# Filler matmuls in two thin stretches of a four-layer cross-attention kernel, and two PSUM copies moved from ScalarE to VectorE

## The chip, the cores and the metric

One Trainium2 chip. The kernel runs on 8 cores, four to a die, and each core works on one of eight batches; the cores exchange nothing. The time is device microseconds of the slowest core. A core's span, from its first to its last instruction in the profile, is a little shorter than the time of the execution. Engines: TensorE (PE; PEld is its weight load), VectorE (DVE), ScalarE (ACT), GpSimd (POOL), SyncE (SP, which issues nearly all DMAs).

## What is computed

Four layers that are unlike each other run one behind the other on x of 128 x 256 float32 per batch; each takes the same context:

```python
# layer 0: non-local block without a softmax (attention is a plain product), folded batch norm
theta, phi, g = conv1x1(x), conv1x1(ctx), conv1x1(ctx)       # 64 channels each
x = x + bn(conv1x1(einsum(theta, phi, g) / N))
# layer 1: 16 heads of width 8 over 256 keys
q, k, v = Wq x + bq, Wk ctx + bk, Wv ctx + bv
p = softmax(q k / sqrt(8))       # then weighted mean and standard deviation of v under p,
x = norm(x) * std + mean         # with which the normalised x is scaled and shifted
# layer 2: layer norm, self attention, layer norm, cross attention (16 heads of 16), layer norm, MLP 256-1024-256 with gelu
# layer 3: layer norm, token shift, five low-rank mixes xk, xw, xv, xr, xg
xxx = tanh((xa + sx * maa_x) @ maa_w1)                       # 5 x 32 wide
xm  = xa + sx * (maa_stack + xxx @ maa_w2)
w   = exp(-exp(time_decay + tanh(xw @ td_w1) @ td_w2))
r, k, v, g = xr @ Wr.T, xk @ Wk.T, xv @ Wv.T, silu(xg @ Wg.T)
# a scan over 128 steps of 32 states of 8 x 8, a group norm, an output product and a gated MLP
```

## The kernel before, in words

Each engine has a program of its own, written out by hand in the order in which it runs; semaphores tie them together. TensorE works strictly in that order, and a wait in its program holds everything behind it. Nothing is planned or scheduled elsewhere.

`keep_warm(n, bank)` puts n matmuls of zeros into TensorE's program: 128 x 128 zeros in bfloat16 (`FILLER`, cleared by GpSimd at the start) against 256 columns of the same, with the result in a PSUM bank that nobody reads before it is written anew. All of them carry line L1015. They wait for nothing; only their place in the program says when they run.

*Layer 0.* TensorE runs 15 fillers (L1036), waits for the context, and computes phi and g (L1039) and the keys of layer 1 (L1041); then one filler. VectorE adds a row of biases to phi and g, once that row has landed, and TensorE multiplies the two (L1045). Then come the product of theta with x (L1048, behind the wait `kq_in` for their DMA), the product with the output weights (L1050), two fillers, and, behind ScalarE's copies of both (`th_ready`, `at_ready`), the product y (L1054). VectorE makes X1 of y, the input of layer 1. TensorE goes on with the values (L1057, behind the wait `vq_in`), a column of biases (L1060) and, behind `x1_ready`, the queries (L1063). VectorE splits queries and keys into bfloat16 parts, TensorE stacks them (L1023, L1030), and the scores of layer 1 begin (L1100).

*Layer 1.* Heads go in eight pairs m = 0 to 7. `scores(h)` (L1100) runs six heads ahead; VectorE takes the negated maximum of each row (L689); GpSimd splits the maxima of a pair into two bfloat16 parts (L384, L385; VectorE for pair 0). `maxima(m)` on TensorE (L1114, L1116) turns them into rows beside the queries of the pair, in PSUM, and counts up `nmt_mm`. One engine copies the result back into `QS` and counts up `nmt_act`; before the change that is always ScalarE:

```python
            def max_rows(m):
                act.wait_ge(nmt_mm, m + 1)
                s.activation(QS[:, m, :], half_row(m), ACT.Copy).then_inc(nmt_act, 1)
```

`shifted_scores(h)` (L1128) waits for it at the first head of a pair, and for the exponential two heads back; `maxima(m + 1)` waits for it too. ScalarE takes the exponentials (L497), and behind that of each even head h it copies the rows of pair h / 2 + 1. VectorE's loop over heads has the reduction, and between some heads small statistics; behind the last head it copies out the first weighted sums (L713).

*Layer 3.* Behind the first layer norm TensorE computes the low-rank tanh inputs (L1337, L1340), the five mixes (L1348, L1350) in the order w, v, k, r, g, the inner product of the decay (L1356, behind `mixed_wvk` from VectorE), the values' first half (L1362, behind `mixed_wvk` 2), the outer product of the decay (L1398), the keys' first half (L1362, behind `mixed_wvk` 3), and spreads the values over the states (L1368). VectorE makes the mixes one by one (L884, L889). The scan, the group norm and the output product (L1454) follow.

Of the kernel before, what the change touches and what calls it, by code (L numbers as in the profile page):

```python
# [26 lines left out]

WEIGHTED_AFTER = {6: [(0, 0)], 8: [(0, 1)], 10: [(1, 0)], 12: [(1, 1)], 13: [(2, 0)], 15: [(2, 1)]}
AHEAD = 6
G = 4  # L30
NG = H1 // G
FF = 4 * N
# [12 lines left out]
NPAIR = H1 // 2  # L45
# [42 lines left out]
def four_layers(nc, first, cols, rows, kv_mask, bits, enc, masks, wh, wo, w_ff1, w_ff2, w3, maa_w1, maa_w2, td_w1, td_w2,  # L88
                sel, gather, out):
    with ExitStack() as stack:  # L90
        def sb(name, shape, dt=F32):
            return stack.enter_context(nc.sbuf_tensor(name, shape, dt))

        def sem(name):
            return stack.enter_context(nc.semaphore(name))
# [28 lines left out]
        def part_of(name):  # L124
            o, n = FIRST[name]
            return fst[:, o:o + n]
# [4 lines left out]
        def cv(name, i=0, parts=P):  # L131
            o = COLS[name][0] + i
            return col[0:parts, o:o + 1]

        def rv(name):
# [25 lines left out]
        QS = sb("QS", [P, NPAIR, N], BF16)  # L161
# [97 lines left out]
        s_mm, s_max, nm_ready, nmt_mm, nmt_act, t_mm, t_exp, pv_mm, ot_ready = (  # L259
            sem(s) for s in ("s_mm", "s_max", "nm_ready", "nmt_mm", "nmt_act", "t_mm", "t_exp", "pv_mm", "ot_ready"))  # L260
# [42 lines left out]
        def pair(bank):  # L303

            return PS[:, bank, :].rearrange("p (k n) -> p k n", k=2)

        def half(bank, i):

            return PS[:, bank, i * N:(i + 1) * N].rearrange("p (e t) -> p e t", e=2)
# [4 lines left out]
        def half_row(m):  # L314

            return PS[:, 5, (m % 2) * N:(m % 2 + 1) * N]
# [5 lines left out]
        def _(sp):  # L322
# [4 lines left out]

            each = lambda x: x.unsqueeze(0).to_broadcast([G, G * D1, x.shape[-1]])
            half_bits = NPART * 2 * P
# [120 lines left out]
        def _(act):  # L450
# [5 lines left out]
            act.wait_ge(const_ready, 1)  # L456
            act.dma_start(MROW[0:P:32, :], kv_mask.partition_broadcast(G)).then_inc(mrow_in, 16)
            act.dma_start(row[0:1, P:NROW_A], rows[P:NROW_A].partition_broadcast(1)).then_inc(mrow_in, 16)
# [29 lines left out]
# [4 lines that stand above are left out]
# [3 lines left out]
            for h in range(H1):  # L495
                act.wait_ge(t_mm, h + 1)
                s.activation(PT[:, h, :, :], pair(3 + h % 2), ACT.Exp, scale=float(D1) ** -0.5).then_inc(t_exp, 1)  # L497
                if h % 2 == 0 and h // 2 + 1 < NPAIR:
                    max_rows(h // 2 + 1)
            for i, hs in enumerate(STAT_HEADS):  # L500
                act.wait_ge(mn_ready, i + 1)
# [123 lines left out]
        def _(dve):  # L625
            v = nc.vector

            def step(ins):
                link(dve, dve_chain, ins)
# [9 lines left out]
            dve.wait_ge(const_ready, 4)  # L639
            for f in range(G):  # L640
                v.memset(MSEL[32 * f:32 * f + 1, :, 0:1], 1.0).then_inc(const_ready, 1)
# [45 lines left out]
            for h in range(H1):  # L687
                dve.wait_ge(s_mm, h + 1)
                v.tensor_reduce(NMX[:, :, h], pair(h % 3), AX.X, ALU.max, negate=True).then_inc(s_max, 1)  # L689
                if h == 1:  # L690
                    dve.wait_ge(s_max, 2)
                    parts = NMP[:, 0, :, :].rearrange("p q (r n) -> p q r n", r=2)
                    step(v.tensor_copy(parts[:, :, :, 1], NMX[:, :, 0:2]))
                    v.tensor_tensor(parts[:, :, :, 2], NMX[:, :, 0:2], parts[:, :, :, 1], ALU.subtract).then_inc(nm_ready, 1)
                if h == 4:
                    f = 3
                    v.tensor_scalar(KS[:, 2 * f:2 * f + 2, :], pair(STACK_BANK[1][f]), cv("max_rows"), None, ALU.add).then_inc(ks_act, 1)
                if h == 6:
                    dve.wait_ge(xm_ready, 1)
                if h in (6, 8):  # L700
                    i, x = (h - 6) // 2, (MF, XM)[(h - 6) // 2]
                    v.bn_stats(MST[:, i, :], x[:, :]).then_inc(mom_ready, 1)
                if h in (10, 12):
                    i = (h - 10) // 2
                    dve.wait_ge(mom_ready, 2)
                    v.bn_aggr(MMV[:, i, :], MST[:, i, :]).then_inc(mom_ready, 1)
                if h == 14:
                    dve.wait_ge(mom_ready, 4)
                    v.scalar_tensor_tensor(out=MOM[:, 2:3], in0=MMV[:, 1, 0:1], scalar=MMV[:, 1, 0:1], in1=MMV[:, 1, 1:2],
                                           op0=ALU.mult, op1=ALU.add).then_inc(mom_ready, 1)  # L710
# [67 lines left out]
            def attention(a):  # L778
# [9 lines left out]
                def masked(k):  # L788
                    dve.wait_ge(sc_mm, 4 * a + k + 1)
                    v.scalar_tensor_tensor(out=SM[:, a, 4 * k:4 * k + 4, :], in0=PS[:, 4 * (k % 2):4 * (k % 2) + G, 0:C], scalar=float(D2) ** -0.5,  # L790
                                           in1=MASKS[:, a, :].unsqueeze(1).to_broadcast([P, 4, C]), op0=ALU.mult,
# [107 lines left out]
            def products(k):  # L899

                e, j0 = k // 2, G * (k % 2)
                dve.wait_ge(sp_mm, k + 1)
# [93 lines left out]
        def _(pe):  # L996
# [15 lines left out]
            def keep_warm(n, bank):  # L1012

                for _ in range(n):
                    mm(pair(bank)[:, 0, :].rearrange("p (r n) -> p r n", r=2), FILLER[:, :], FILLER[:, :].unsqueeze(1).to_broadcast([P, 2, P]),  # L1015
                       start=True, stop=True)
# [22 lines left out]
                last = mm(PS[:, 0, j * 128:(j + 1) * 128], CTX[:, j * 128:(j + 1) * 128], part_of("w_pg"), start=True, stop=True)  # L1039
            last.then_inc(pg_mm, 1)  # L1040
            mm(PS[:, 4, 0:N], part_of("wk"), CTX, start=True, stop=True).then_inc(k_mm, 1)  # L1041
            keep_warm(1, 7)
            pe.wait_ge(pg_ready, 1)
            for j in range(2):
                last = mm(PS[0:CI, 1, 0:CI], PG[:, j, CI:2 * CI], PG[:, j, 0:CI], start=(j == 0), stop=(j == 1))  # L1045
            last.then_inc(mt_mm, 1)
            pe.wait_ge(kq_in, 16)
            mm(PS[0:CI, 2, 0:N], part_of("theta"), X0, start=True, stop=True).then_inc(th_mm, 1)  # L1048
            pe.wait_ge(mt_ready, 1)
            mm(PS[0:CI, 1, CI:CI + 128], MT[:, :], part_of("ww")[0:CI], start=True, stop=True).then_inc(at_mm, 1)  # L1050
            keep_warm(2, 7)
            pe.wait_ge(th_ready, 1)
            pe.wait_ge(at_ready, 1)
            mm(PS[:, 5, 0:N], AT[:, :], TH[:, :], start=True, stop=True).then_inc(y_mm, 1)  # L1054
            pe.wait_ge(vq_in, 16)
            for j in range(2):
                last = mm(PS[:, 3, j * 128:(j + 1) * 128], CTX[:, j * 128:(j + 1) * 128], part_of("wv"), start=True, stop=True)  # L1057
# [1 line left out]
            pe.wait_ge(mrow_in, 32)  # L1059
            mm(PS[:, 3, N:N + 1], row[0:1, P:2 * P], ONES[:, 0:1], start=True, stop=True).then_inc(v_mm, 1)  # L1060

            pe.wait_ge(x1_ready, 1)
            mm(PS[:, 5, N:2 * N], part_of("wq"), X1[:, :], start=True, stop=True).then_inc(q_mm, 1)  # L1063
            pe.wait_ge(bits_in, 16)
# [101 lines left out]
            maxima(0)  # L1166
            for h in range(4, AHEAD):
                scores(h)
            pe.wait_ge(ks_act, 3)
            for h in range(H1):  # L1170
                shifted_scores(h)
                if h + AHEAD < H1:
                    scores(h + AHEAD)
                if h % 2 == 0 and h // 2 + 1 < NPAIR:
# [168 lines left out]
            for f in (MIX_W, MIX_V, MIX_K, MIX_R, MIX_G):  # L1343
                pe.wait_ge(tanh_ready, 2 if f == MIX_G else 1)
                for e in range(2):
                    to = half(MIX_BANK[f], 0)[:, e, :]
                    if f < 4:
                        last = mm(to, MW2[DM * f:DM * f + DM, e * P:(e + 1) * P], TX[DM * f:DM * f + DM, :], start=True, stop=True)  # L1348
                    else:
                        last = mm(to, MW2B[:, e * P:(e + 1) * P], TXB[:, :], start=True, stop=True)  # L1350
                last.then_inc(mix_mm, 1)
            weight3 = lambda n: lambda c, e: W3[:, c, n, e * P:(e + 1) * P]
            mixed = lambda f: lambda c: XMX[:, f, c, :]
            pe.wait_ge(mixed_wvk, 1)
            for c in range(2):
                last = mm(PS[0:DD, 0, 0:C], TW1[:, c, :], XMX[:, MIX_W, c, :], start=(c == 0), stop=(c == 1))  # L1356
            last.then_inc(tanh_mm, 1)

            def project_half(to, n, f, e):

                for c in range(2):
                    last = mm(to, W3[:, c, n, e * P:(e + 1) * P], XMX[:, f, c, :], start=(c == 0), stop=(c == 1))  # L1362
                return last
# [33 lines left out]
            for e in range(2):  # L1397
                last = mm(PS[:, 0, C + e * C:C + (e + 1) * C], TW2[:, e * P:(e + 1) * P], TD[:, :], start=True, stop=True)  # L1398
            last.then_inc(td2_mm, 1)
            pe.wait_ge(mixed_wvk, 3)  # L1400
            project_half(half(1, 0)[:, 0, :], 1, MIX_K, 0).then_inc(k3_mm, 1)
            pe.wait_ge(v3_ready, 1)
# [152 lines left out]
```

## Time and profile before

| | |
|---|---|
| three runs | 125.65, 126.36 (median), 126.85 us |
| the profiled execution | 126.41 us |
| span of its slowest core (core 0) | 124.6 us |
| spans of cores 0 to 7 | 124.6, 124.1, 120.3, 119.3, 120.5, 118.9, 124.0, 124.1 us |
| mean granted clock of cores 0 to 7 | 0.943, 0.943, 0.969, 0.986, 0.972, 0.983, 0.943, 0.943 |
| busy in core 0, of its span | TensorE 87%, VectorE 61%, ScalarE 53%, GpSimd 20% |

The granted clock is the share of TensorE's 2.4 GHz that the chip lets through: 1.00, or 0.50, which is 1.2 GHz. All times inside the kernel are microseconds from the core's own first instruction. Matmuls are pipelined and their ends are modelled: a group of them looks longer than the room it takes, and the distance from the start of one group to the start of the next is the better measure.

### The profile page before, as it was taken

The numbers are of one execution on the slowest core, as the hardware profiler recorded it, in microseconds if no ns is written. First come the engines' busy times: TensorE is split into PE (matmuls) and PEld (weight loads), VectorE is DVE, ScalarE is ACT, GpSimd is POOL, SyncE is SP. The second block draws the span as 40 slices with busy tenths as digits, with TensorE's granted clock in tenths as the row PEclk, the third lists the DMA queues.
The fourth block names the chain that finished last, engine by engine and source line by source line (L and its number), as shares of the span: only waits on it lengthen the run. The fifth ranks groups of instructions, "written<-read, shape, count | busy, mean of one in ns | idle before, by whom it ended". The sixth has DMA issues, their size and how long they took to land.

```text
span 124.6 us, 2408 instructions; the slowest of 8 cores (118.9 to 124.6 us)
## 1 busy us (share of the span) xinstructions
PE 108.1 (87%) x910; PEld 74.9 (60%) x910; DVE 76.2 (61%) x206; ACT 66.1 (53%) x184; POOL 24.4 (20%) x49
## 2 busy tenths in 40 slices
PE   7729998999999976979888889899896999999890
PEld 5513653555447665644665646698674899665580
DVE  4017347998457656997649994400739189953732
ACT  2202047788857417897555987575375622431460
POOL 3001100522581310800003400000007208400000
PEclk9975559999999999999999999999999599999998
DMA  3456899999983000000000000000000000000001
GB/s 92 79 162 106 245 347 296 304 335 318 327 330 153 17 0 0 5 0 0 0 5 0 0 0 5 0 0 0 0 5 0 0 3 5 5 0 0 0 0 42
DMA packets 4094, 9.93 MB, mean 80 GB/s; under 512 B 1041, under 2 KB 2674, under 8 KB 3698
## 3 DMA queue, kind: packets, MB, share of 16 engines
q1 hardware_dynamic: 4072, 9.77, 25.2%
q8 instruction: 7, 0.11, 0.4%
q14 instruction: 5, 0.04, 0.1%
q10 hardware_dynamic: 10, 0.00, 0.0%
HBM read 9.64 MB, written 0.13 MB: 78 GB/s over the span
## 4 chain that ended last, share of the span: by engine, by line
PE 61%; DVE 19%; ACT 8%; DMA 6%; issue 3%; POOL 1%; SPq 1%; DVEq 0%; POOLq 0%; ACTq 0%
PE PS L1015 7%; DMA fst<-in_first_dram 6%; ACT AREA L542 4%; PE PS L1128 4%; PE PS L1368 4%; PE PS L1142 4%; PE PS L1323 3%; PE PS L1329 3%; DVE XH L771 2%; DVE AREA L790 2%; PE PS L1003 2%; DVE NMX L802 2%; PE PS L1267 2%; PE PS L1304 2%; PE PS L1023 2%
## 5 line engine op out<-in xcount | busy, mean ns | idle before, releaser
L1015 PE MATMUL PS<-FILLER 128*128 128x256 bf16 x214 | 31.7, 287 | 1.6 <-POOL FILLER L367 0.9
L1015 PEld LDWEIGHTS PS<-FILLER 128*128 128x128 bf16 x214 | 20.4, 102 | 8.2 <-issue 2.2
L542 ACT ACTIVATE AREA<-AREA,NMX 128x128 f32<-128x128 f32 x32 | 12.3, 387 | 1.8 <-DVE NMX L802 1.8
L689 DVE TENSOR_REDUCE NMX<-PS 128x2 f32<-128x512 f32 x16 | 10.3, 682 | 1.0 <-PE PS L1100 0.9
L497 ACT ACTIVATE AREA<-PS 128x512 f32<-128x512 f32 x16 | 9.0, 596 | 2.4 <-PE PS L1128 2.0
L410 POOL TENSOR_TENSOR AREA<-AREA,FILL 128x512 f32<-128x512 f32 x4 | 5.0, 1276 | 20.8 <-DVE AREA L790 20.8
L1290 PE MATMUL PS<-IDENT,AREA 128*128 128x128 f32 x32 | 5.2, 285 | 1.8 <-ACT AREA L542 1.8
L790 DVE SCALAR_TENSOR_TENSOR AREA<-PS,MASKS 128x512 f32<-128x512 f32 x8 | 5.5, 686 | 1.6 <-PE PS L1249 1.6
L431 POOL TENSOR_TENSOR WORK<-WORK,SX 128x256 f32<-128x256 f32 x2 | 1.4, 725 | 24.4 <-ACT WORK L578 24.4
L542 ACT ACTIVATION_READ_ACCUMULATOR AREA<-AREA,NMX 128x1 f32 x32 | 6.0, 186 | 0.0
L525 ACT ACTIVATE LNX<-PS,col 128x128 f32<-128x128 f32 x5 | 2.3, 458 | 6.6 <-PE PS L1206 6.6
L1290 PEld LDWEIGHTS PS<-IDENT,AREA 128*128 128x128 f32 x32 | 3.4, 140 | 4.0 <-ACT AREA L542 4.0
L802 DVE TENSOR_REDUCE NMX<-AREA 128x4 f32<-128x512 f32 x8 | 5.5, 684 | 0.5 <-POOL AREA L410 0.5
L1128 PE MATMUL PS<-QS,KS 64*128 64x256 bf16 x32 | 5.5, 272 | 0.2 <-ACT QS L491 0.2
L1100 PE MATMUL PS<-KS,QS 64*128 64x256 bf16 x32 | 5.0, 271 | 0.3 <-ACT QS L483 0.2
L471 ACT ACTIVATE KS<-PS,col 128x512 bf16<-128x512 f32 x3 | 2.0, 691 | 6.2 <-PE PS L1030 6.2
L1249 PE MATMUL PS<-KT,QT 32*128 32x128 f32 x64 | 4.0, 320 | 1.1 <-ACT QT L531 0.9
L1142 PE MATMUL PS<-AREA,VV 128*32 128x256 f32 x64 | 4.9, 390 | 0.0
L1368 PE MATMUL PS<-V,SEL 128*128 128x127 f32 x32 | 4.9, 319 | 0.0
L1368 PEld LDWEIGHTS PS<-V,SEL 128*128 128x128 f32 x32 | 4.8, 239 | 0.0
L875 DVE COPY LNX<-ENC 128x2 f32<-128x2 f32 x2 | 0.2, 169 | 7.4 <-PE PS L1329 7.4
L914 DVE TENSOR_TENSOR_SCAN AREA<-WORK,PS 128x512 f32<-128x512 f32 (+1 forms) x5 | 4.8, 989 | 0.0
(275 smaller groups left out, 228.1 us busy)
## 6 DMA issues: line engine op xcount, KB each, us to landing
W<-in_w_ff_dram SPq DMA_DIRECT2D x2, 1024.0 KB, 14.1
W<-in_w_dram SPq DMA_DIRECT2D x1, 2048.0 KB, 17.6
WH<-in_wh_dram SPq DMA_DIRECT2D x2, 768.0 KB, 12.7
SEL<-in_sel_dram SPq DMA_DIRECT2D x1, 704.0 KB, 17.8
row<-in_rows_dram SPq DMA_DIRECT2D x1, 640.0 KB, 14.9
WO<-in_wo_dram SPq DMA_DIRECT2D x1, 512.0 KB, 13.7
BITS<-in_bits_dram SPq DMA_DIRECT2D x2, 192.0 KB
fst<-in_first_dram SPq DMA_DIRECT2D x1, 256.0 KB, 2.6
```

The costliest lines, as they stand in the source:

```text
L410: g.tensor_tensor(SM[:, a, hs, :], SM[:, a, hs, :], FILL[:, a, :].unsqueeze(1).to_broadcast([P, 4, C]), ALU.add).then_inc(sc_filled, 1)
L497: s.activation(PT[:, h, :, :], pair(3 + h % 2), ACT.Exp, scale=float(D1) ** -0.5).then_inc(t_exp, 1)
L542: last = s.activation(SM[:, a, h, :], SM[:, a, h, :], ACT.Exp, bias=NMX2[:, a, h:h + 1], accum_out=RS2[:, a, n:n + 1])
L689: v.tensor_reduce(NMX[:, :, h], pair(h % 3), AX.X, ALU.max, negate=True).then_inc(s_max, 1)
L790: v.scalar_tensor_tensor(out=SM[:, a, 4 * k:4 * k + 4, :], in0=PS[:, 4 * (k % 2):4 * (k % 2) + G, 0:C], scalar=float(D2) ** -0.5, in1=MASK ...
L802: v.tensor_reduce(NMX2[:, a, 4 * k:4 * k + 4], SM[:, a, 4 * k:4 * k + 4, :], AX.X, ALU.max, negate=True).then_inc(sc_nmax, 1)
L1015: mm(pair(bank)[:, 0, :].rearrange("p (r n) -> p r n", r=2), FILLER[:, :], FILLER[:, :].unsqueeze(1).to_broadcast([P, 2, P]), start=True, ...
L1100: last = mm(PS[:, h % 3, q * N:(q + 1) * N], QS[r:r + ROWS1, m, q * 128:(q + 1) * 128], KS[r:r + ROWS1, m, :], start=True, stop=True)
L1128: last = mm(PS[:, 3 + h % 2, k * N:(k + 1) * N], KS[r:r + ROWS1, m, k * 128:(k + 1) * 128], QS[r:r + ROWS1, m, :], start=True, stop=True)
L1142: last = mm(PS[32 * i:32 * i + 32, 6 + j % 2, (j // 2) * N:(j // 2 + 1) * N], VV[:, k, VC * h:VC * h + 32], PT[:, h, k, :], start=(k == 0) ...
L1290: last = tr(PS[:, bank, g * C:(g + 1) * C], SM[:, a, 4 * k + g, :], IDENT[:, :])
L1368: last = mm(quarter(SPREAD_BANK[k])[:, j, 1:C], SEL[:, 3 + G * (k % 2) + j, :], V3[:, k // 2, 0:C - 1], start=True, stop=True)
```

## The change

TensorE's program gets more fillers: nine instead of one behind the key product, four ahead of the theta product, three instead of two ahead of y, five behind y, two ahead of the query product; and in layer 3 seven behind the mixes, three behind the inner decay product, two behind the outer one. And in layer 1 the rows of maxima of pairs 3 and 6 are written back by VectorE, behind the reductions of heads 9 and 15, instead of ScalarE. All else is as it was.

```diff
+DVE_ROWS = (3, 6)
@@ ScalarE, loop over heads
-                if h % 2 == 0 and h // 2 + 1 < NPAIR:
+                if h % 2 == 0 and h // 2 + 1 < NPAIR and h // 2 + 1 not in DVE_ROWS:
                     max_rows(h // 2 + 1)
@@ VectorE, loop over heads, behind the reduction of head h
+                if (h - 3) // 2 in DVE_ROWS and h % 2:
+                    m = (h - 3) // 2
+                    dve.wait_ge(nmt_mm, m + 1)
+                    v.tensor_copy(QS[:, m, :], half_row(m)).then_inc(nmt_act, 1)
@@ TensorE, layer 0
             mm(PS[:, 4, 0:N], part_of("wk"), CTX, start=True, stop=True).then_inc(k_mm, 1)
-            keep_warm(1, 7)
+            keep_warm(9, 7)
             pe.wait_ge(pg_ready, 1)
...
             last.then_inc(mt_mm, 1)
+            keep_warm(4, 7)
             pe.wait_ge(kq_in, 16)
             mm(PS[0:CI, 2, 0:N], part_of("theta"), X0, start=True, stop=True).then_inc(th_mm, 1)
...
-            keep_warm(2, 7)
+            keep_warm(3, 7)
             pe.wait_ge(th_ready, 1)
             pe.wait_ge(at_ready, 1)
             mm(PS[:, 5, 0:N], AT[:, :], TH[:, :], start=True, stop=True).then_inc(y_mm, 1)
+            keep_warm(5, 7)
             pe.wait_ge(vq_in, 16)
...
+            keep_warm(2, 7)
             pe.wait_ge(x1_ready, 1)
             mm(PS[:, 5, N:2 * N], part_of("wq"), X1[:, :], start=True, stop=True).then_inc(q_mm, 1)
@@ TensorE, layer 3
                 last.then_inc(mix_mm, 1)
+            keep_warm(7, 2)
...
             last.then_inc(tanh_mm, 1)
+            keep_warm(3, 2)
...
             last.then_inc(td2_mm, 1)
+            keep_warm(2, 2)
             pe.wait_ge(mixed_wvk, 3)
```

## Rows read from the trace of the kernel before

**Rows 1.** Stretches of core 0: from:to, length, busy (instructions) per engine, granted clock

```profile
5.00:7.88 2.88, 0.88 (x7) 0.35 (x5) 0.42 (x1) 0.15 (x1) 0.00 (x0) 1.00 0.56 139
7.88:18.12 10.24, 8.98 (x59) 4.65 (x63) 5.12 (x16) 1.60 (x5) 1.47 (x3) 0.50 0.75 217
...
92.00:96.62 4.62, 3.60 (x37) 2.55 (x35) 3.25 (x9) 2.25 (x9) 2.27 (x3) 1.00 0.01 4
96.62:100.04 3.42, 3.22 (x15) 3.12 (x15) 0.62 (x4) 1.88 (x4) 0.79 (x1) 0.50 0.00 0
```

**Rows 2.** A stretch of core 5, the same view

```profile
5.00:14.00 9.00, 8.01 (x90) 4.33 (x89) 6.19 (x19) 2.54 (x7) 1.47 (x3) 1.00 0.87 221
```

**Rows 3.** A stretch of core 3, the same view

```profile
90.50:97.00 6.50, 5.90 (x46) 5.34 (x47) 4.89 (x13) 3.24 (x10) 2.98 (x4) 1.00 0.00 1
```

**Rows 4.** Timeline of TensorE, core 0, first stretch: start, length, operation [idle before it]

```profile
7.25 0.45 PE L1045 MATMUL PS<-PG 128*64 128x64 f32 x4 [1.82 <-DVE PG L648]
9.14 1.12 PE L1048 MATMUL PS<-fst 128*64 128x256 f32 x2 [1.44 <-DMA fst<-in_first_dram]
...
11.34 1.22 PE L1054 MATMUL PS<-TH,AT 64*128 64x256 f32 x2
12.49 1.22 PE L1057 MATMUL PS<-fst 128*128 128x128 f32 x4
...
14.15 1.22 PE L1063 MATMUL PS<-X,fst 128*128 128x256 f32 x2
...
19.38 0.29 PE L1100 MATMUL PS<-KS,QS 64*128 64x256 bf16 x2
```

**Rows 5.** Timeline of TensorE, core 5, the same operations

```profile
6.31 0.60 PE L1048 MATMUL PS<-fst 128*64 128x256 f32 x2
...
7.78 0.67 PE L1054 MATMUL PS<-TH,AT 64*128 64x256 f32 x2 [0.19 <-ACT AT L467]
8.91 0.71 PE L1057 MATMUL PS<-fst 128*128 128x128 f32 x4 [0.46 <-DMA fst<-in_first_dram]
...
9.86 0.70 PE L1063 MATMUL PS<-X,fst 128*128 128x256 f32 x2
10.50 0.51 PE L1023 MATMUL PS<-KP,BITS 32*128 32x256 bf16 x12
...
13.54 0.40 PE L1100 MATMUL PS<-KS,QS 64*128 64x256 bf16 x4
```

**Rows 6.** Chain that ended last, core 0: start, length, link

```profile
89.54 1.64 PE PS L1015 x15
```

**Rows 7.** Timeline of core 0, VectorE making X1

```profile
12.67 0.48 DVE L675 SCALAR_TENSOR_TENSOR X<-PS,bn,X0S 128x256 f32<-128x256 f32 x1 [0.75 <-PE PS L1054]
```

**Rows 8.** Timeline of TensorE, core 0, second stretch

```profile
94.40 0.65 PE L1356 MATMUL PS<-WORK,TW 128*64 128x128 f32 x4 [0.69 <-DVE WORK L889]
95.37 0.71 PE L1362 MATMUL PS<-WORK,W 128*128 128x128 f32 x4 [0.33 <-DVE WORK L889]
...
96.93 1.22 PE L1362 MATMUL PS<-WORK,W 128*128 128x128 f32 x4 [0.20 <-DVE WORK L889]
...
113.82 1.13 PE L1454 MATMUL PS<-W,AREA 128*128 128x256 f32 x4 [0.25 <-DVE AREA L960]
```

**Rows 9.** Timeline of TensorE, core 3, the first and last of these

```profile
90.57 0.65 PE L1356 MATMUL PS<-WORK,TW 128*64 128x128 f32 x4 [0.69 <-DVE WORK L889]
...
108.53 1.13 PE L1454 MATMUL PS<-W,AREA 128*128 128x256 f32 x4 [0.25 <-DVE AREA L960]
```

**Rows 10.** Timeline of core 0, layer 1, around pairs 3 and 6

```profile
27.12 1.27 DVE L689 TENSOR_REDUCE NMX<-PS 128x2 f32<-128x512 f32 x2
...
27.53 0.38 ACT L491 ACTIVATE QS<-PS 128x256 bf16<-128x256 f32 x1
...
32.22 0.41 DVE L713 COPY OT<-PS 128x256 f32<-128x256 f32 x1
...
32.37 0.39 ACT L491 ACTIVATE QS<-PS 128x256 bf16<-128x256 f32 x1
```

## The prediction

> **What bounds the kernel now.** I read the table of cores first. All eight run the same program, the time is that of the slowest, and they fall into two kinds: cores 0, 1, 6 and 7 took 124.0 to 124.6 us at a mean granted clock of 0.943, cores 2 to 5 took 118.9 to 120.5 us at 0.969 to 0.986. The 4 us between the kinds go with the clock of TensorE, so the next view is the table of stretches, and there the column of the granted clock. In core 0 it is 0.50 (1.2 GHz) in two spells, of 10.24 us and 3.42 us [rows 1]; 1 - 0.5 x 13.66 / 124.6 = 0.945 is nearly its whole mean of 0.943, so elsewhere it is 1.00 (2.4 GHz). The third view is TensorE's timeline, for what the engine did ahead of each fall. Ahead of the first it was busy 0.88 us of 2.88; it stood still for 1.82 us until VectorE had added a row of biases that was waiting for its DMA, and after the clock's fall at 7.88 was still waiting, 1.44 us in all, for theta and x [rows 1, 4]. Core 5 does the same work with hardly a pause (8.01 us busy of 9.00) and keeps 1.00 throughout [rows 2]. Ahead of the second fall there is no long pause. TensorE is busy 3.60 us of 4.62, between small float32 products that wait for VectorE [rows 1]. Core 3, in the same work, was busy 5.90 us of 6.50 and kept 1.00 [rows 3]; so this stretch lies on the edge.
>
> At half clock TensorE itself is the bound in both spells: its products stand behind one another, and in the first spell VectorE and ScalarE wait for them. In the long middle between them the clock is full, and the change touches only two operations there.
>
> **The change, part by part.** It adds no DMA and moves none, and SyncE's queue is as before. GpSimd issues the same instructions.
>
> *Price of a filler.* Fifteen in a row at full clock take 1.64 us, 0.109 us each [rows 6]. At half clock I estimate twice that, 0.22 us. The first stretch gets 8 + 4 + 1 + 5 + 2 = 20 more, the second 7 + 3 + 2 = 12.
>
> *First stretch, core 0, if the clock stays at 1.00.* I go from product to product, and take the spacing at full clock from core 5 [rows 4, 5].
> - The eight more behind the key product: 8 x 0.109 = 0.87 us in a pause of 1.82 us. Cost 0.
> - The four ahead of the theta product: 0.44 us in a pause of 1.44 us. Cost 0, and that product starts at 9.14 as before, for its DMA decides.
> - Theta product (L1048) to y product (L1054): 11.34 - 9.14 = 2.20 us before, 7.78 - 6.31 = 1.47 at full clock. Gain 0.73. The third filler here (one more) lies beside ScalarE's copies, for which TensorE still stood idle in core 5. Cost 0.
> - y product to value product (L1057): 12.49 - 11.34 = 1.15 us before. In core 5 this step waited for a DMA, so I can't take its spacing. I take the query product instead, which has as many passes and columns: 10.50 - 9.86 = 0.64 us from its start to the next work, less than 0.71, its whole duration [rows 5]. With five fillers on the path, 0.64 + 0.55 = 1.19 us. Loss 0.04.
> - Value product to query product (L1063): 14.15 - 12.49 = 1.66 us before, 9.86 - 8.91 = 0.95 at full clock, and two fillers, 0.22: 1.17. Gain 0.49.
> - Query product to first scores (L1100): 19.38 - 14.15 = 5.23 us before, 13.54 - 9.86 = 3.68 at full clock. Gain 1.55.
>
> The sum is 0.73 - 0.04 + 0.49 + 1.55 = 2.73 us. What is late next? The query product would start at 9.14 + 1.47 + 1.19 + 0.95 + 0.22 = 12.97. It needs X1, for which VectorE was idle 0.75 us ahead of 12.67, so X1 can be done by 11.92 + 0.48 = 12.40 [rows 7]. That holds by 0.57 us; without this cover the gain shrinks by what X1 is late.
>
> The cores that don't lose the clock there pay for the fillers instead, as they have less pause to hide them. If none of the 20 were hidden, core 5 would lose 20 x 0.109 = 2.18 us: 118.9 + 2.2 = 121.1 before any gain in the second stretch, which it needs as well. Less the 1.46 us of the next paragraph that is 119.6, under what is left for core 0 (below). It doesn't become the slowest.
>
> *Second stretch.* From the decay product (L1356) to the output product (L1454) core 0 takes 113.82 - 94.40 = 19.42 us, with the spell; core 3, without it, 108.53 - 90.57 = 17.96 [rows 8, 9]. Gain 1.46. The fillers lie in pauses of 0.69, 0.33 and 0.20 us [rows 8]; 0.76, 0.33 and 0.22 us of them are at most 0.07, 0.00 and 0.02 us too long. Cost 0 to 0.09, I take 0.05, since the pauses are counted from modelled ends.
>
> *Why I expect the clock to hold.* Ahead of the first fall core 0 had 0.88 us of work in 2.88; 8 fillers put 0.87 us into this. Ahead of the second, 12 fillers put 1.3 us into stretches where a core with slightly denser work already kept it [rows 1, 3].
>
> A rule speaks against the second half of this. The Trainium skill, TensorE: Matmul & The Clock Gate, section "Why this matters for your kernels", ties a loss of throughput in mid-kernel to a long pause of TensorE between bursts of matmuls. By that rule there is nothing to fill at 92 to 96 us; the trace disagrees, for the clock fell there without one, the longest pause shown being 0.69 us [rows 8]. By the rule the second spell would stay, and that is the first rival.
>
> *The two rows of maxima.* ScalarE issues two copies fewer, VectorE two more, 0.41 us each by its copy of the same source shape [rows 10]. Each comes with a wait for TensorE's matmuls of that pair (nmt_mm), behind which stand VectorE's reductions of the next heads, and for those wait TensorE's scores three heads on and GpSimd's splitting of the next pair but one.
> - Pair 3: ScalarE waited for the same semaphore and began at 27.53, so it is up before VectorE has done head 9, which it begins at 27.12. Two reductions take 1.27 us, so the copy starts 0.6 to 0.7 us behind 27.12 and ends at 28.13 to 28.23. ScalarE ended at 27.91: TensorE's next shifted scores (head 6) get their row 0.22 to 0.32 us later. ScalarE gains nothing, as its next exponential waits for TensorE.
> - Pair 6: the copy takes the slot of VectorE's copy at 32.22 and ends at 32.63; if the semaphore came only when ScalarE began, 32.78. ScalarE ended at 32.76. Between -0.13 and +0.02.
> - VectorE's later work moves by up to 0.41 us, which reaches TensorE only where it has no slack.
>
> From -0.13 to +0.43 in all; I take +0.15, half of the delay of pair 3, since part of it meets waits that TensorE has anyway.
>
> *Sum.* The profiled execution took 126.41 us, of which 124.6 us are the span of core 0 and 1.8 us lie around it. 124.6 - 2.73 - 1.46 + 0.05 + 0.15 = 120.6, and with the 1.8 us, **122.4 us**. The profiled execution is within 0.05 us of the median of the three runs, 126.36, so the forecast stands against that as it is.
>
> **Rivals.**
> - *The second spell stays* (the fillers stand there, but the clock asks for something else). For it: pauses alone don't explain the fall. Against: core 3. 122.4 + 1.46 = 123.9 us.
> - *The first spell is put off, not removed*: the waits for DMAs leave the fillers islands, and the clock falls two or three us later, from the value product on. Price 0.49 + 1.55 and two fillers at twice the price, 0.22: 2.26. 124.7 us. One core of four is enough, as the slowest counts.
> - *VectorE becomes the bound at 27 to 33 us*: its two copies come whole onto the path, 0.82 instead of 0.15. 123.1 us. Against it: by 32 us it had no more reductions waiting.
> - *The other side: the clock falls at 7.88 as before, and fillers stand on the path at half clock.* Then five, two and one of them, 8 x 0.22 = 1.76 us, are added to a spell that is no shorter. It decides if in any of cores 0, 1, 6, 7 the granted clock is 0.50 where the y product runs. With the second spell gone too, 126.4 + 1.8 - 1.3 (1.46 less the 0.2 for the second fillers and the copies) = 126.9 us; with it there, 126.4 + 1.8 + 0.2 = 128.4 us. This is also the case that the fillers don't act on the clock at all. For it: the half clock lasted 10.24 us although TensorE was busy 8.98 us of them [rows 1]. Against: core 5 does the same work and never lost it [rows 2].
>
> **How the numbers follow.** My forecast 70%; second spell stays 7%; first put off 8%; VectorE 3%; cold fillers 126.9 us 6%; cold fillers 128.4 us 6%. The predicted time is 122.4 us. Its own range is 121.4 to 123.3: the bounds of the two copies (-0.3, +0.3), and the landing of DMAs, by which the three runs differ (-0.7, +0.5). To leave out no more than 2 in 10 it has to reach the first two rivals: 121.3 to 124.7 us. About 1% is what a measurement of this kernel can tell from no change, 125.1 to 127.6 us. Faster: 70 + 7 + 8 + 3 = 88%. Same: 6%. Slower: 6%.
>
> **What would show it.** Right: cores 0, 1, 6, 7 at a mean clock near 1, first scores of core 0 near 16.6 us, 18.0 us from the decay product to the output product, spans of all cores within 2.5 us of each other, and core 5 or 4 slower in its first 14 us than before. Wrong: a row of 0.50 between 8 and 18 us in any core, or between 92 and 101; a first product of the scores in core 0 later than 17.5 us; a pause of TensorE ahead of the scores of heads 6 or 12 that ends with VectorE's copy and is over 0.4 us. What would make it wrong without any of these is DMAs that land later than they did here.

## The result, and the profile after

| | before | after |
|---|---|---|
| median of four runs | 126.15 us (125.65 to 126.85) | 122.09 us (121.81 to 122.48) |
| ratio | | 0.968, 95% interval 0.961 to 0.975 |
| the profiled execution | 126.41 us | 122.48 us |
| span of its slowest core | 124.6 us (core 0) | 120.7 us (core 4) |

The ratios here and below leave out executions in which one half of the chip ran at a lower clock and took over 1% longer than the other, or which took over 1.5% longer than the fastest of the same kernel; as `path_only` and `nine_only` lose the clock in single cores themselves, that leaves one and two of five there, and for these the times themselves are told.

The table of cores comes first, as before: span, and mean granted clock of TensorE.

```profile
core 0: 118.0 us, clock 1.000
core 1: 119.4 us, clock 1.000
core 2: 118.7 us, clock 0.996
core 3: 118.8 us, clock 1.000
core 4: 120.7 us, clock 1.000
core 5: 119.3 us, clock 1.000
core 6: 119.2 us, clock 1.000
core 7: 119.3 us, clock 0.997
```

Before, four cores stood at 0.943. Now none is under 0.996, in this execution and in the three others. The spans lie within 2.7 us of each other (5.7 before). The slowest core is another one, so core 4 is read from here on. Its stretches (columns as in [rows 1]: length, busy time of TensorE, its weight loads, VectorE, ScalarE and GpSimd, granted clock, then the DMA engines' share and GB/s):

```profile
5.00:7.88 2.88, 2.06 (x13) 1.33 (x13) 0.72 (x2) 0.00 (x0) 0.00 (x0) 1.00 0.58 147
7.88:18.12 10.24, 8.80 (x102) 5.12 (x103) 6.45 (x19) 3.34 (x8) 1.35 (x3) 1.00 0.76 220
90.50:97.00 6.50, 6.50 (x62) 5.46 (x58) 4.55 (x12) 3.56 (x10) 3.06 (x4) 1.00 0.00 0
```

The 10.24 us at 0.50 of [rows 1] are at 1.00, and the same stretch holds 102 matmuls in place of 59, added fillers among them. TensorE's timeline of core 4 answers to [rows 4]:

```profile
5.81 1.19 PE L1020 MATMUL PS<-FILLER 128*128 128x256 bf16 x9
7.82 0.45 PE L1050 MATMUL PS<-PG 128*64 128x64 f32 x4 [0.82 <-DVE PG L649]
8.20 0.61 PE L1020 MATMUL PS<-FILLER 128*128 128x256 bf16 x4
9.18 0.65 PE L1054 MATMUL PS<-fst 128*64 128x256 f32 x2 [0.36 <-DMA fst<-in_first_dram]
...
10.70 0.67 PE L1060 MATMUL PS<-TH,AT 64*128 64x256 f32 x2
11.29 0.72 PE L1020 MATMUL PS<-FILLER 128*128 128x256 bf16 x5
11.85 0.61 PE L1064 MATMUL PS<-fst 128*128 128x128 f32 x4
...
12.70 0.39 PE L1020 MATMUL PS<-FILLER 128*128 128x256 bf16 x2
12.93 0.60 PE L1071 MATMUL PS<-X,fst 128*128 128x256 f32 x2
...
15.45 0.83 PE L1028 MATMUL PS<-QP,BITS 32*128 32x256 bf16 x24 [0.50 <-DMA BITS<-in_bits_dram]
...
16.85 0.40 PE L1108 MATMUL PS<-KS,QS 64*128 64x256 bf16 x4
```

The pauses of 1.82 and 1.44 us are down to 0.82 and 0.36; the theta product starts at 9.18, where core 0 had it at 9.14; the first scores come at 16.85 in place of 19.38. One wait is new: half of the bits, with which the queries are stacked, landed at 15.4 us. The second stretch, against [rows 8, 9]:

```profile
91.20 0.94 PE L1020 MATMUL PS<-FILLER 128*128 128x256 bf16 x7
92.07 0.65 PE L1365 MATMUL PS<-WORK,TW 128*64 128x128 f32 x4
92.65 0.50 PE L1020 MATMUL PS<-FILLER 128*128 128x256 bf16 x3
92.99 0.66 PE L1372 MATMUL PS<-WORK,W 128*128 128x128 f32 x4
...
109.92 1.13 PE L1465 MATMUL PS<-W,AREA 128*128 128x256 f32 x4 [0.25 <-DVE AREA L965]
```

From the decay product to the output product are 109.92 - 92.07 = 17.85 us (19.42 in core 0 before, 17.96 in core 3), and all eight cores have 17.84 or 17.85. Then the two rows of maxima, against [rows 10]:

```profile
25.01 0.39 PE L1136 MATMUL PS<-QS,KS 64*128 64x256 bf16 x2
...
25.18 0.41 DVE L699 CAST QS<-PS 128x256 bf16<-128x256 f32 x1
...
25.43 1.31 ACT L498 ACTIVATE AREA<-PS 128x512 f32<-128x512 f32 x2 [0.38 <-PE PS L1136]
...
25.74 0.38 PE L1136 MATMUL PS<-QS,KS 64*128 64x256 bf16 x2
...
29.90 0.41 DVE L699 CAST QS<-PS 128x256 bf16<-128x256 f32 x1
...
30.30 0.54 PE L1136 MATMUL PS<-QS,KS 64*128 64x256 bf16 x4
```

At pair 3 the shifted scores of two heads lie 25.74 - 25.01 = 0.73 us apart (0.52 before, at 27.54 and 28.06 in core 0): 0.21 us later. The 0.38 us for which ScalarE is idle lie ahead of the first of the two; there it had made the copy before, 0.38 us long [rows 10]. At pair 6 the next step comes 0.12 us sooner.

Put together as distances on TensorE, core 0 before and core 4 after: first scores 19.38 to 16.85, -2.53 us; from there to the turned heads of layer 1 (the first product of its weighted sums `OT` with the identity) 16.69 to 16.78, +0.09; to the decay product 58.33 to 58.44, +0.11; to the output product 19.42 to 17.85, -1.57; to the end 10.77 both times. The sum is -3.90 us, the difference of the spans (124.59 to 120.69).

### The profile page after: what moved, and what is told of

Read it like the earlier page. It is cut to its first block, busy times and chain, and to the rows that moved or that the text cites. A ratio compares the mean times of both kernels' runs of the same rounds, so it can differ in the third digit from the quotient of the medians.

```text
span 120.7 us, 2472 instructions; the slowest of 8 cores (118.0 to 120.7 us)
## 1 busy us (share of the span) xinstructions
PE 106.8 (89%) x942; PEld 74.9 (62%) x942; DVE 76.8 (64%) x208; ACT 65.5 (54%) x182; POOL 24.3 (20%) x49
## 3 DMA queue, kind: packets, MB, share of 16 engines
HBM read 9.64 MB, written 0.13 MB: 81 GB/s over the span
## 4 chain that ended last, share of the span: by engine, by line
PE 57%; DVE 16%; DMA 9%; ACT 8%; issue 3%; SPq 2%; POOL 1%; DVEq 0%; POOLq 0%; ACTq 0%
DMA BITS<-in_bits_dram 9%; PE PS L1020 8%; ACT AREA L543 4%; PE PS L1136 4%; PE PS L1150 4%; PE PS L1331 3%; PE PS L1378 3%; PE PS L1337 3%; DVE XH L776 2%; DVE AREA L795 2%; PE PS L1008 2%; DVE NMX L807 2%; PE PS L1275 2%; PE PS L1312 2%; PE PS L1108 2%
## 5 line engine op out<-in xcount | busy, mean ns | idle before, releaser
L1020 PE MATMUL PS<-FILLER 128*128 128x256 bf16 x246 | 35.7, 283 | 1.6 <-POOL FILLER L368 0.9
L1020 PEld LDWEIGHTS PS<-FILLER 128*128 128x128 bf16 x246 | 23.1, 101 | 9.2 <-issue 2.8
L1257 PEld LDWEIGHTS PS<-KT,QT 32*128 32x128 f32 x64 | 2.6, 183 | 2.7 <-issue 2.5
L1136 PEld LDWEIGHTS PS<-QS,KS 64*128 64x128 bf16 x32 | 1.8, 94 | 3.8 <-ACT AREA L498 1.8
```

Source lines behind the costliest of these rows:

```text
L1136: last = mm(PS[:, 3 + h % 2, k * N:(k + 1) * N], KS[r:r + ROWS1, m, k * 128:(k + 1) * 128], QS[r:r + ROWS1, m, :], start=True, stop=True)
L1257: last = mm(PS[:, 4 * (t % 2) + g, 0:C], QT[32 * g:32 * g + 32, a, t, :], KT[32 * g:32 * g + 32, a, t // 2, :], start=True, stop=True)
```

## The experiments

Diffs are against the changed kernel. Two theories stood at first. The one of the prediction: the gain is the clock, and the fillers hold it because TensorE works denser. The rival: the gain comes from elsewhere (order, the VectorE copies, a filler that merely occupies the engine).

### The first stretch alone

```diff
-DVE_ROWS = (3, 6)
+DVE_ROWS = ()
-            keep_warm(7, 2)
...
-            keep_warm(3, 2)
...
-            keep_warm(2, 2)
```

> Only the 20 fillers of the first stretch, no others, ScalarE writes all rows of maxima. If the fillers act through the granted clock alone, the two stretches add up: the first spell of 0.50 is gone in all cores, the second one (3.4 us) stays in most, the product y to the first scores takes 5.7 us as with the whole change, decay product to output product 19.4 to 19.6 us where the spell is, and the time is 126.2 - 2.7 = 123.5 us (122.9 to 124.1). Rival, that each stretch alone gets next to nothing because the slowest core has another reason: 125.5 us or more.

Measured: 123.18 us, ratio to the kernel before 0.977 (0.962 to 0.992). The steps of the first stretch were those of the changed kernel in all eight cores (1.52 us from theta to y, 1.15 to the values, 1.08 to the queries, 3.50 to the first scores), and in the profile no core lost the clock there. The second spell was left in two cores only, 0 and 1, with 19.58 us from the decay product to the output product; that it stays in most was wrong (before, it was in six). Why fillers some 80 us earlier make it rarer wasn't tried. Core 0 is the slowest:

```profile
92.00:100.00 8.00, 7.80 (x54) 7.49 (x53) 4.81 (x9) 3.10 (x8) 1.94 (x4) 0.79 0.01 2
```

### The second stretch alone

The rest of the first stretch is as before too.

```diff
-DVE_ROWS = (3, 6)
+DVE_ROWS = ()
-            keep_warm(9, 7)
+            keep_warm(1, 7)
```

> Only the 12 fillers of the second stretch. Clock theory: the first spell stays in the late cores (10.2 us at 0.50), the second is gone in all, decay to output product 17.8 to 18.0 us in every core, time 126.2 - 1.46 = 124.7 us (124.2 to 125.3). Rival, that no long pause means nothing to fill: 126.2 us and the second spell still there.

Measured: 124.79 us, ratio 0.993 (0.986 to 1.001). All eight cores took 17.85 us from the decay product to the output product. Six still lost the clock in the first stretch, core 0 among them:

```profile
92.00:100.00 8.00, 8.00 (x77) 6.96 (x78) 5.79 (x15) 4.12 (x12) 3.06 (x4) 1.00 0.01 3
8.00:18.00 10.00, 10.00 (x79) 5.40 (x79) 5.12 (x16) 2.22 (x5) 1.42 (x3) 0.52 0.98 286
```

So each group of fillers keeps the clock in its own stretch; the first also made the second spell rarer. The two gains, against this chip's 125.93 us, are 2.75 and 1.14 us, together 3.9. By the time alone the second can't be told from no change, as its interval reaches 1.001; that it is there is read from the 17.85 us.

### The rows of maxima alone

Every other added filler is left out as well.

```diff
-            keep_warm(9, 7)
+            keep_warm(1, 7)
```

> Only VectorE's write-back of pairs 3 and 6, no filler. Expected from the trace of the change: first scores to the first turned heads 16.78 us instead of 16.69 in every core, +0.09 us, the two spells as before, and a time that can't be told from before (125.7 to 126.8 us). Rival, that VectorE's copies pay elsewhere, by freeing ScalarE: that distance under 16.69 us.

Measured: 126.23 us, ratio 1.006 (1.000 to 1.011). From the first scores to the turned heads 16.77 to 16.81 us in most cores, 16.69 before. Both spells are there. By the trace this part of the change costs 0.1 us and gains nothing; the time is too coarse to show it.

### The same fillers with one row of weights

Same places, same number and same columns, but the added fillers contract over one partition and not over 128; so for all 32 of them.

```diff
-            def keep_warm(n, bank):
+            def keep_warm(n, bank, ks=slice(0, P)):
-    mm(..., FILLER[:, :], FILLER[:, :].unsqueeze(1).to_broadcast([P, 2, P]), ...)
+    mm(..., FILLER[ks, :], FILLER[ks, :].unsqueeze(1).to_broadcast([ks.stop - ks.start, 2, P]), ...)
-            keep_warm(4, 7)
+            keep_warm(4, 7, slice(96, 97))
```

> The whole change, but the 32 added fillers multiply one row (of the 128 partitions) instead of 128, with as many columns and the same place in the program. They take TensorE the same time. If what helps is that TensorE is occupied and goes on without a restart, the time stays at 122.1 us (121.5 to 122.8). If they act through the clock and the clock follows the work in the array and not the occupation, the granted clock falls again in the first stretch in the late cores and in the second stretch in most, fillers stand on the path at half clock, and the time is 126.5 to 128.5 us.

Measured: 128.92 us, ratio 1.023 (1.012 to 1.034). In the profile the clock fell in the first stretch in seven cores, in the second in four, where most were expected. Over its four executions 31 cores of 32 had a mean clock under 0.99. Core 1 in this kernel, ahead of its fall and in it:

```profile
7.00:10.54 3.54, 3.54 (x22) 1.92 (x22) 2.35 (x8) 0.63 (x2) 0.21 (x1) 1.00 0.74 193
10.54:17.36 6.82, 6.82 (x74) 3.24 (x71) 2.84 (x8) 2.16 (x4) 0.90 (x2) 0.50 0.90 255
```

Core 4 of the changed kernel in the same stretches:

```profile
7.00:10.54 3.54, 2.35 (x16) 1.21 (x15) 1.56 (x6) 0.83 (x3) 0.57 (x1) 1.00 0.56 154
10.54:17.36 6.82, 5.99 (x84) 3.75 (x83) 4.55 (x14) 1.75 (x5) 0.61 (x1) 1.00 0.84 241
```

By the profile's busy time TensorE worked *more* ahead of the fall (3.54 us of 3.54 against 2.35), at full clock in both, and lost the clock. That the fillers only occupy the engine is rejected: what they do in the array counts. It also shows the prediction's rival with the other sign at work: with the clock lost, the five fillers on the path bring the step from y to the values to 2.3 us (1.15 before), and the kernel is slower than before.

### Which fillers are needed, and what do they cost

Four kernels on one chip, with the changed kernel itself among them.

> The changed kernel itself, beside the three that follow, on their chip. Both theories: a ratio of 0.968 to the kernel before, some 122 us, granted clock near 1.00 in every core, 3.50 us from the query product to the first scores.

Measured: 121.93 us (121.77 to 122.02), ratio 0.967 (0.962 to 0.972), as expected; lowest clock of any core in five executions 0.996.

```diff
-DVE_ROWS = (3, 6)
+DVE_ROWS = (6,)
-            keep_warm(3, 7)
+            keep_warm(2, 7)
...
-            keep_warm(5, 7)
...
-            keep_warm(2, 7)
             pe.wait_ge(x1_ready, 1)
```

> The changed kernel without the added fillers that stand on the path in the first stretch (one of three ahead of the y product, the five ahead of the value product, the two ahead of the query product), and with VectorE writing back the row of pair 6 alone. The nine and the four fillers in the pauses and all of the second stretch stay. Theory A, the fillers in the two pauses keep the clock and the rest only cost time: the clock stays at 1.00, the y product to the value product takes 0.63 us in place of 1.15, the value product to the query product 0.95 in place of 1.08, and first scores to the turned heads 16.57 in place of 16.78, so 0.05 + 0.52 + 0.13 + 0.21 = 0.9 us less than the changed kernel, some 121.2. Theory B, the fillers on the path are needed too: the clock falls at or behind the value product, the query product to the first scores takes up to 5.2 us in place of 3.50, and the kernel takes 123 to 124 us.

Measured: 121.84 us (121.49 to 122.57), ratio 0.967 (0.961 to 0.972): no faster than the changed kernel. The clock kept 1.00 in the first stretch of all cores in the profile; in one of five executions one core lost it (0.969). The steps came out as expected but for the third filler: y to the values 0.60, values to queries 0.95, first scores to turned heads 16.57; theta to y stayed at 1.52, and the queries to the first scores took 0.11 longer (3.61), since behind the two fillers the query product itself had taken 0.53 and not 0.63 to the next work. A core without waits is 0.8 us faster, and the median span over five executions fell from 119.55 to 118.7 us. The slowest core did not follow. Core 0 in the profile:

```profile
12.33 0.70 PE L1069 MATMUL PS<-X,fst 128*128 128x256 f32 x2 [0.30 <-DVE X L676]
...
14.99 0.83 PE L1028 MATMUL PS<-QP,BITS 32*128 32x256 bf16 x24 [0.54 <-DMA BITS<-in_bits_dram]
...
16.39 0.40 PE L1106 MATMUL PS<-KS,QS 64*128 64x256 bf16 x4
```

Its scores wait for the bits, 16.39 - 14.94 = 1.45 us behind their landing, as in core 4 above (16.85 - 15.40 = 1.45). A core with late bits gains nothing from a shorter path ahead of them. So theory A is right on the clock in four executions of five, and wrong on the time.

```diff
-            keep_warm(9, 7)
+            keep_warm(1, 7)
...
-            keep_warm(4, 7)
             pe.wait_ge(kq_in, 16)
```

> The changed kernel with the key product's one filler as before and none ahead of the theta product, so the two pauses are empty as before; the fillers on the path, the second stretch and the rows of maxima stay. Theory A: the clock falls ahead of the theta product as it did before in the cores whose DMAs land late, the fillers on the path run at half clock, and the first stretch takes about 1.2 us longer than before in these (the y product to the value product 2.3 us in place of 1.15); with the second spell gone, 126 us. Theory B: the fillers on the path keep the clock or bring it back early, the query product to the first scores takes about 3.5 us, and the kernel takes 122 to 123 us.

Measured: 124.91 us (124.20 to 126.99). In the profile cores 2, 3, 6 and 7 lost the clock between 8.3 and 9.8 us, the four in which the product of phi and g started latest (7.32 to 7.73 us; 5.48 to 6.62 in the others). Core 6, where the fillers on the path ran at half clock:

```profile
8.32 1.11 PE L1053 MATMUL PS<-fst 128*64 128x256 f32 x2 [0.55 <-DMA fst<-in_first_dram]
...
10.73 1.22 PE L1059 MATMUL PS<-TH,AT 64*128 64x256 f32 x2
11.88 1.25 PE L1020 MATMUL PS<-FILLER 128*128 128x256 bf16 x5
12.92 1.06 PE L1063 MATMUL PS<-fst 128*128 128x128 f32 x4
...
18.49 0.39 PE L1107 MATMUL PS<-KS,QS 64*128 64x256 bf16 x4
```

Five cold fillers cost 2.19 - 1.15 = 1.04 us, as expected by theory A. But the spell lasted 6.8 us and not 10.24, so the first scores came at 18.49 and the kernel fell between the two forecasts. Why the spell was shorter wasn't tried; the kernel before has one of 6.82 us too (core 4, from 9.64 us), so the added fillers need not be the reason.

```diff
-DVE_ROWS = (3, 6)
+DVE_ROWS = (6,)
-            keep_warm(4, 7)
             pe.wait_ge(kq_in, 16)
```

Those on the path are left out as in `trimmed`.

> As the second kernel of this call, but without the four fillers ahead of the theta product too: of the first stretch only the nine behind the key product are left. Theory A1, the stretch ahead of the first fall (5 to 8 us) is what has to be filled: the clock stays at 1.00, and the time is that of the second kernel, some 121.2 us. Theory A2, both pauses have to be filled: in the cores that wait more than a microsecond for theta and x the granted clock is 0.50 from about there, the query product to the first scores takes 5.2 us in them, and the kernel takes 124 to 125 us.

Measured: 123.01 us (121.18 to 123.43). The profiled execution was the fastest, at 1.00 in the first stretch throughout; in three of the five, 123.0 to 123.4 us, some core stood at 0.972. Theory A1 is right in the profiled execution; in the others some core lost the clock, as A2 has it. That late DMAs decide it is likely but not shown, as those executions were not profiled. Cores under 0.99 were found in four of five executions here, in one of five with the four fillers added, in none of 14 of the changed kernel with those on the path too (the four of the result, five here, five with the later loads held back, below). Fillers on the path thus seem to pay for safety more than for speed, though one execution of five is little to go by.

### Holding back the later loads

What makes the bits late? SyncE issues the encoder's tile and the projections of layer 2 right behind them.

```diff
             sp.dma_start(IDENT[:, :], masks[:, 2, :]).then_inc(ident_in, 16)
+            sp.wait_ge(vq_in, 16)
             sp.dma_start(ENC[:, :, :], enc).then_inc(enc_in, 16)
```

> The kernel without the path fillers (the row of pair 6 alone, nine and four fillers in the pauses), in which SyncE also waits for the block of weights with the value's before it issues the encoder's tile and all later loads. In its profile the scores of the slowest core followed 1.45 us behind the second half of the bits, which landed at 14.94 us there and at 12 to 13 us in most other cores. Theory C, the loads issued behind the bits, of all the cores, take bandwidth from them: the bits land by 12.9 us in every core, the slowest core is within 0.7 us of the median one, and the kernel takes 121.0 us. Theory D, the bits are late for another reason: they land at 14 us or later in some core as before, and the time stays at 121.8 us, or rises if a held load (the encoder's tile, the projections of the cross attention) comes late.

Measured: 120.97 us (120.80 to 121.30), ratio 0.961 (0.954 to 0.967). The bits landed between 11.2 and 12.1 us in all eight cores (11.2 to 14.9 without the hold), and no core waits for them. The slowest core, 4, was another case: it waited 0.48 us for the block of weights with the value's, lost the clock for 3.4 us behind it, and took 119.5 us, 0.9 us over the median core (theory C had 0.7). Core 0 again:

```profile
12.02 0.51 PE L1029 MATMUL PS<-KP,BITS 32*128 32x256 bf16 x12
...
13.61 0.84 PE L1029 MATMUL PS<-QP,BITS 32*128 32x256 bf16 x24
...
15.00 0.40 PE L1107 MATMUL PS<-KS,QS 64*128 64x256 bf16 x4
```

The 0.9 us that the shorter path lost to the DMA are there now; the held loads were waited for nowhere. On the landing and the time theory C holds. The 121.84 us of `trimmed` are of another chip, but the changed kernel took 121.93 us there and 121.91 with the hold here. Whether they take the bandwidth on the core's own 16 DMA engines or among the cores, this doesn't tell.

> The changed kernel with the same hold in SyncE's queue. Its slowest core was 0.5 us behind the median one in the profiles so far. Theory C: the bits land by 12.9 us in every core, so no core waits for them, and the kernel takes 121.5 us. Theory D: 122.0 us as without the hold.

Measured: 121.91 us (121.35 to 122.00), ratio 0.966 (0.959 to 0.973). The bits came at 11.6 to 12.6 us, as expected, but the time stayed: here the slowest cores, 0 and 4, were late from the start (theta product at 9.05 and 9.12), and waited for no bits. So here theory D has the time right. On this chip every run of the shorter kernel was faster than every run of this one. Of all the kernels here `trimmed_hold` is the fastest, 4.0% under the kernel before.

### Parts of the second stretch

```diff
-            keep_warm(3, 2)
...
-            keep_warm(2, 2)
             pe.wait_ge(mixed_wvk, 3)
```

> The changed kernel with the seven fillers of the second stretch and without its three and its two. The seven stand in the longest pause ahead of the second fall (0.69 us before). Theory P, it is the longest pause that costs the clock: the clock stays at 1.00, 17.85 us from the decay product to the output product in every core, 122.0 us. Theory Q, it is how densely TensorE works over the whole stretch: the second spell comes back in some cores (19.4 us between these products), 123.0 to 123.5 us.

Measured: 122.04 us, ratio 0.968 (0.961 to 0.976); 17.84 or 17.85 us between the two products in every core.

```diff
-            keep_warm(7, 2)
```

> The changed kernel without the seven fillers of the second stretch, with its three and its two. The longest pause, 0.69 us, is empty as before. Theory P: the second spell is back in about half of the cores, as before, and the kernel takes 123.5 us. Theory Q: five fillers in the last microseconds ahead of the fall put 0.5 us of work there; the spell is gone or rarer, between 122.0 and 123.5 us. Both: the decay product comes 0.1 us earlier, as the seven no longer stand ahead of it.

Measured: 122.03 us, ratio 0.966 (0.958 to 0.975); the profiled execution is not in the ratio and took 124.51 us, for core 1 (below). The decay product came 58.29 to 58.33 us behind the turned heads and not 58.44, and the output product 17.95 to 17.97 behind it: what the seven delay they give back. The spell was in no core, though the longest pause is as in [rows 8, 9]. Core 3:

```profile
90.47 0.65 PE L1364 MATMUL PS<-WORK,TW 128*64 128x128 f32 x4 [0.69 <-DVE WORK L894]
91.06 0.50 PE L1020 MATMUL PS<-FILLER 128*128 128x256 bf16 x3
91.45 0.71 PE L1371 MATMUL PS<-WORK,W 128*128 128x128 f32 x4
```

Either part is enough, so no single pause decides. Each theory missed one of the two kernels: P this one, and Q `seven_only`, where the spell should have come back in some cores. One profile of each is weak evidence, for `first_only` kept the clock here in six of eight cores with no filler at all. The mean clocks of all executions, which don't tell the stretch, say more: under 0.99 were 9 cores of 32 in `first_only`, none of 32 in the executions of `seven_only` that the ratio keeps, and one of 48 here, core 1, with the profiled execution counted. In the same profile core 1 lost it in the first stretch, with all 20 fillers in place, when the block of weights for the values came late:

```profile
10.90 0.72 PE L1020 MATMUL PS<-FILLER 128*128 128x256 bf16 x5
12.78 0.71 PE L1064 MATMUL PS<-fst 128*128 128x128 f32 x4 [1.15 <-DMA fst<-in_first_dram]
...
14.04 1.06 PE L1071 MATMUL PS<-X,fst 128*128 128x256 f32 x2
```

The fall is at 13.9 us. The added fillers make the loss rare; they don't exclude it.

## Why the prediction came out as it did

Forecast 122.4 us, measured 122.09 (122.48 in the profile); the mechanism, the clock in two stretches, is what the runs show. Two steps missed: the way from the queries to the first scores, and the free place for the four fillers ahead of the theta product. Step by step:

- *First stretch*, forecast -2.73 us, measured -2.53 in the slowest core, -2.99 from theta on in a core without waits. The steps were 1.52 (forecast 1.47), 1.15 (1.19), 1.08 (1.17) and 3.93 (3.68). The last was mis-sized twice: without the wait for the bits it takes 3.50, and the wait adds 0.43. That the bits could be late next was not seen; the check of what is late next looked at X1 alone.
- *The four ahead of the theta product*, forecast 0, as its DMA decides. That holds in core 4, and that its 9.18 us lie so near to the 9.14 forecast for core 0 is luck. In the seven other cores no DMA holds this product; it starts 0.91 or 0.92 us behind the product of phi and g, against 0.28 in five cores of `nine_only`, which leaves the four out. So there they cost 0.63 us on the path. In the chain that ended last in core 5 of the changed kernel they stand right ahead of it:

```profile
7.73 0.54 PE PS L1020 x4
```

- *The third filler* costs nothing, as forecast: 1.52 us also with two.
- *Price on the path.* Five fillers 0.55 us (1.15 against 0.60; forecast 0.55), two 0.02 net (0.13, of which 0.11 come back; forecast 0.22).
- *Second stretch.* 17.85 us, forecast 17.96 + 0.05. The seven fillers delay the decay product by 0.11, which comes back behind it. Net cost 0, an end of the range given.
- *The rows of maxima.* +0.09, forecast +0.15: pair 3 +0.21 (forecast 0.22 to 0.32), pair 6 -0.12 (forecast -0.13 to +0.02).
- *Which core.* The 1.8 us around the span and the sum of 120.6 held (120.7). But they were worked out for core 0, and this is where the prediction was loose: in the execution after, core 0 had its DMAs early and was the fastest (theta product at 6.96, span 118.0), and core 4 had them late. Late landings wander from core to core, and the forecast held because *some* core has them. So "core 0 near 16.6" came true as 16.85 in core 4, and the spans lie within 2.7 us, not 2.5. That core 5 doesn't become the slowest held (119.3; estimate 119.6). The prediction counts the first spell in cores 0, 1, 6 and 7 alone, but cores 2, 3 and 4 had lost the clock in the first stretch too, for 3.4, 3.4 and 6.8 us; only core 5 had kept it.
- *The range.* Its parts add up to 121.4 to 123.2, not 123.3.
- *The rival by rule.* The Trainium skill, TensorE: Matmul & The Clock Gate, section "Why this matters for your kernels", ties the loss to long pauses of TensorE. In the second stretch the runs disagree: the longest pause was 0.69 us where the clock fell [rows 8], 12 fillers kept it, and five kept it with that pause left open. The Trainium skill, TensorE: Matmul & The Clock Gate, section "A second HAM failure mode: psum-queue depth-cycling", tells of a kernel in which frequent short idles of TensorE make the clock go to and fro; that is nearer to this stretch.
- *The other side.* Cold fillers on the path, 128.4 us with both spells left, is near what `one_row` shows at 128.9; the spells of its slowest core, 10.24 and 6.83 us, are longer than that sum has them.

## What to carry to other kernels

Read the granted clock by stretch and core ahead of anything else, and compare with a core that kept it: the distance between the same two products at either clock is the gain to be had. Fill pauses that end with a DMA or another engine, where a filler costs nothing, but look at every core for whether the pause is there: in cores whose DMAs land early the same fillers stand on the path. Put fillers on the path only for the executions in which DMAs land late. Then ask what the slowest core waits for: a shorter path gave nothing until the loads behind the needed one were held back.

## What the runs showed of the hardware

- A matmul over one row of weights took as long as one over 128 and didn't hold the clock: ahead of the theta product the four of either kind take 0.54 us from their start to that product's (core 0 of `one_row`, core 5 of the changed kernel), and with one row seven of eight cores fell to 0.50 in the first stretch.
- A busy TensorE in the profile is no sign that the clock will hold: 3.54 us of 3.54 ahead of a fall, 2.35 of 3.54 where it held.
- Loads issued some 2 us behind a transfer delayed it: with them held back the bits landed at 11.2 to 12.6 us in 16 core traces, without at 11.2 to 15.4 in 24, in 11 of them later than 12.6.
